# Pixels on partitions for the mixing, and the mixed image kept in SBUF by quarters, with a banded fp32 depthwise step

**Profile.** The page is one execution under the profiler, slowest core; times in us unless marked ns, Lnnn a source line. Parts: engine busy times, 40 slices in busy tenths (PEclk is TensorE's granted clock), DMA queues, the critical chain, the costliest instruction groups (busy, mean ns, idle before and its releaser), DMA issues.

```text
span 1368.0 us, 12946 instructions; the slowest of 8 cores (1351.1 to 1368.0 us)
## 1 busy us (share of the span) xinstructions
PE 1232.5 (90%) x4891; PEld 900.5 (66%) x4891; DVE 961.5 (70%) x845; ACT 649.5 (47%) x993; POOL 165.6 (12%) x294
## 2 busy tenths in 40 slices
PE   5998699999999999999999999987677486997996
PEld 4787577777777777777777777843223254675674
DVE  2676739898898898998998897855353143553696
ACT  4343335665666556566656644110001233565974
POOL 2111010100100100100101100001011011221221
PEclk9999899999999999999999999988779798998998
DMA  9999825657557657557657445959999999999786
GB/s 259 248 243 268 214 71 161 140 154 191 136 158 191 141 153 190 134 160 191 140 157 183 110 110 119 250 130 287 324 316 292 296 287 295 270 224 266 212 238 178
DMA packets 69868, 276.54 MB, mean 202 GB/s; under 512 B 9859, under 2 KB 26924, under 8 KB 51364
## 3 DMA queue, kind: packets, MB, share of 16 engines
q0 software_dynamic: 25952, 137.55, 39.5%
q1 hardware_dynamic: 43610, 135.10, 35.6%
q10 hardware_dynamic: 244, 3.06, 0.8%
HBM read 172.60 MB, written 103.07 MB: 202 GB/s over the span
## 4 chain that ended last, share of the span: by engine, by line
PE 70%; DMA 8%; issue 4%; DVE 3%; ACT 2%; SPq 0%; POOL 0%; POOLq 0%; ACTq 0%
PE banks L713 37%; PE banks L927 16%; PE banks L729 8%; PE banks L882 5%; DMA x<-v_x 3%; DMA v_x<-v 3%; DMA x_group_b<-x 2%; DVE v_sum_a L985 1%; PE banks L783 1%; DMA v_sum_b<-in_x 1%; PE banks L831 1%; ACT x_turned L1264 1%; PE banks L802 0%; PE banks L762 0%; ACT v_last_tap L1326 0%
## 5 line engine op out<-in xcount | busy, mean ns | idle before, releaser
L713 PE MATMUL banks<-x_moving,x_turned 128*128 128x480 f32 x3072 | 760.4, 402 | 21.2 <-ACT x_turned L1264 21.2
L713 PEld LDWEIGHTS banks<-x_moving,x_turned 128*128 128x128 f32 x3072 | 581.9, 190 | 179.2 <-issue 65.3
L985 DVE SCALAR_TENSOR_TENSOR v_sum_a<-v_rows_a,v_dw,v_sum_a 96x2048 f32<-96x2048 f32 (+1 forms) x120 | 266.7, 2222 | 43.3 <-ACT v_sum_a L1321 40.5
L985 DVE SCALAR_TENSOR_TENSOR v_sum_b<-v_rows_b,v_dw,v_sum_b 96x2048 f32<-96x2048 f32 x113 | 265.2, 2347 | 30.2 <-ACT v_sum_b L1321 27.4
L882 PE MATMUL banks<-v_in,out_w 96*96 96x512 f32 x216 | 117.2, 696 | 19.9 <-DMA v_in<-v 16.9
L729 PE MATMUL banks<-v_x,w_fold 96*96 96x512 f32 x256 | 131.3, 593 | 1.8 <-ACT v_rows_b L1301 1.2
L1301 ACT ACTIVATE v_rows_b<-banks,v_bias 96x512 f32<-96x512 f32 x64 | 43.7, 683 | 136.8 <-PE banks L729 136.8
L1301 ACT ACTIVATE v_rows_a<-banks,v_bias 96x512 f32<-96x512 f32 x64 | 43.7, 682 | 135.6 <-PE banks L729 135.6
L972 DVE TENSOR_TENSOR x_turned<-x_turned_raw,x_turned 128x1152 fp32r<-128x1152 f32 x64 | 86.2, 1348 | 24.3 <-ACT x_turned L1264 24.3
L1139 DVE TENSOR_TENSOR x_in<-banks,x_in 96x1024 f32<-96x1024 f32 x54 | 64.9, 1217 | 49.9 <-PE banks L882 49.9
L882 PEld LDWEIGHTS banks<-v_in,out_w 96*96 96x96 f32 x216 | 39.5, 189 | 87.5 <-issue 57.6
(11 more groups left out here) (236 smaller groups left out, 1223.2 us busy)
## 6 DMA issues: line engine op xcount, KB each, us to landing
x_turned_raw<-in_x_tiles SPq DMA_DIRECT2D x64, 576.0 KB, 6.7
v_x<-in_x POOLq DMA_DIRECT2D x48, 768.0 KB, 11.5
v<-v_last_tap POOLq DMA_DIRECT2D x30, 768.0 KB, 9.5
x_in<-in_x SPq DMA_DIRECT2D x27, 768.0 KB, 18.8
v_in<-v SPq DMA_DIRECT2D x27, 768.0 KB, 22.4
x<-x_in POOLq DMA_DIRECT2D x27, 768.0 KB, 13.3
v<-v_sum_b POOLq DMA_DIRECT2D x16, 768.0 KB, 7.4
v<-v_sum_a POOLq DMA_DIRECT2D x15, 768.0 KB, 7.4
```

What stands on the lines that cost most here:

```text
L713: ins = nc.tensor.matmul(bank(k)[:, 0:LAGN], xt[:, slot, start:start + 128], xm[:, first:first + 5, p * C:(p + 1) * C], start=(r == 0 and ...
L985: nc.vector.scalar_tensor_tensor(o, vb[u % 2][:, dy:dy + rows, dx:dx + W], v_dw[:, t:t + 1], o, ALU.mult, ALU.add).then_inc(v_tap, 1)
```

**Old kernel.**

| what | value |
|---|---|
| median time, slowest core | 1383.5 us (1383.36 to 1383.64) |
| profiled execution: its own time | 1369.77 us |
| profiled execution: span of the slowest core | 1368.0 us |
| PE / PEld / DVE / ACT busy | 1232.5 / 900.5 / 961.5 / 649.5 us |
| moved by DMA over the span | 276.54 MB, mean 202 GB/s |
| HBM read / written | 172.60 / 103.07 MB |
| PE matmuls of the first stage (L713) | 760.4 us busy |
| PE matmuls of the mixing (L882) | 117.2 us (from v_in) and 25.4 us (from the buffers named v_x) |
| DVE addition of x (L1139), 96x1024 | 1217 ns each |
| ACT eviction (L1455), 128x512 | 678 ns each |
| stages 250 to 750 us: PE, DVE busy of 250 us | 250.00 and 248.81, 224.01 and 222.59 us |

**Reference program.**

```python
def reference(x, ...):
    def _L0_conv_ref(x, qkv_w, qkv_dw_w, proj_w):      # 6 heads of 16 channels
        qkv = _conv(x, qkv_w, 'VALID')                 # 1x1, 96 -> 288
        qkv = _conv(qkv, qkv_dw_w, 'SAME', groups=288) # 3x3 depthwise
        q, k, v = jnp.split(qkv, 3, axis=1)            # each to (B, heads, 16, H*W)
        q = q / norm(q); k = k / norm(k)               # over the pixels
        attn = softmax(einsum('bhcn,bhdn->bhcd', q, k) * 16 ** -0.5)
        return _conv(einsum('bhcd,bhdn->bhcn', attn, v), proj_w, 'VALID')

    def _L1_conv_ref(x, w1, gamma, beta, mean, var, w2, b2, bias):
        h1 = mean(x, axis=(2, 3)) @ w1.T               # 96 -> 24
        h1 = sigmoid((h1 - mean) * rsqrt(var + BN_EPS) * gamma + beta)
        weight = (h1 @ w2.T + b2).reshape(B, 96, 3, 3) # one 3x3 filter per image and channel
        return depthwise_3x3_same(x, weight) + bias

    # _gn: group norm over 32 groups of 3 channels, no scale or shift
    x = x + _L0_conv_ref(_gn(x), ...)                  # this sum is called x1
    x = x + _L1_conv_ref(_gn(x), ...)
    return x                                           # x: (8, 96, 256, 256) float32
```

**Modification.** Mixing: v and x are stored and loaded so that a unit's v is the stationary operand, 128 pixels (64 columns x 2 rows) at a time, and a 97-row `out_w1` (the matrix and a row with the negative mean) is the moving one, with 96 columns; the result has pixels on partitions. Sixteen such fp32 matmuls make a unit. The sum with x, loaded as blocks of 128 x 1536, goes to one of two SBUF buffers, each a quarter of the image (8 units and one row pair), and no x1 goes to DRAM. Depthwise step: for each channel of each quarter VectorE makes a 128 x 128 band matrix (two, for two row shifts) and TensorE multiplies it in plain fp32 with 128 columns of x1, two matmuls for a channel; ScalarE evicts 128 x 128 with the bias, and four channels are stored as one 256 KB block in a layout that the host puts in order. The columns where two of the four 64-wide strips meet are mixed and filtered apart, with channels on partitions (12 columns in, 6 out). Nine units run ahead of the first channel; then every 12 channels one unit follows. The load ring holds 3 units, where it held 6. v gets an interleaved layout (row pairs) already in the first stage, so that the three middle taps of its depthwise step are two instructions each.

```diff
@@ -146,45 +146,83 @@
 
...
+CB = H // 2 // CHUNKS
+UB = U // 2
+NUNITS = NU + 1
+CU = NU // CHUNKS
+GC = 4
+NGROUPS = CHUNKS * C // GC
+NCHAN = CHUNKS * C
+V_RING = 3
+Y_RING = 4
+D_RING = 6
+LEAD = 4
 NV = TAPS + 2
-EDGE = NS - 1
-
-
...
+def last_events():
+
+    events = [("unit", u) for u in range(CU + 1)]
+    for k in range(CHUNKS):
+        for c in range(C):
+            events.append(("channel", k * C + c))
+            step = C // CU
+            if k + 1 < CHUNKS and c % step == step - 1 and c + 1 < C:
+                events.append(("unit", (k + 1) * CU + (c + 1) // step))
+            if c == EDGE_AT[k]:
+                events.append(("edge", k))
+            if c > EDGE_AT[k] and (c - EDGE_AT[k]) % EDGE_STEP == 0 and (c - EDGE_AT[k]) // EDGE_STEP < TAPS:
+                events.append(("tap", (k, (c - EDGE_AT[k]) // EDGE_STEP)))
+        if k + 1 < CHUNKS:
+            events.append(("unit", (k + 2) * CU))
     return events
...
+    v_dram = nc.dram_tensor("v", [C, H // 2 + 1, 2 * W], f32, kind="Internal").ap()
...
+        x1_even = sb("x1_even", [128, C, STRIPS, CB + 1], stack=x1_stage)
...
+        v_in = [sb(f"v_in_{n}", [K1, UB, 2 * W], stack=after_stage) for n in range(V_RING)]
+        x_in = [sb(f"x_in_{n}", [128, STRIPS * C * UB], stack=after_stage) for n in range(V_RING)]
...
+        x1_odd = sb("x1_odd", [128, C, STRIPS, CB + 1], stack=after_stage)
...
+        bands = [sb(f"bands_{n}", [128, 2, MC], stack=after_stage) for n in range(D_RING)]
         after_stage.close()
+        x1 = [x1_even, x1_odd]
...
 
             def load_unit(u):
 
-                i = u % IN_RING
-                if u >= IN_RING:
-
-                    sp.wait_ge(x1_added, (u - IN_RING + 1) * PIECES)
-                    sp.wait_ge(x1_stored[i], u // IN_RING * 16)
-                if u == IN_PAST:
-
-                    sp.wait_ge(v_made, NU * UP)
-                if u == IN_PAST + 1:
-
+                i = u % V_RING
+                if u >= V_RING:
+                    sp.wait_ge(mixed, halves_done("unit", u - V_RING))
+                    sp.wait_ge(v_edge_taken, u - V_RING + 1)
+                    sp.wait_ge(mixed_taken, halves_done("unit", u - V_RING))
+                if u < LATE:
+                    sp.wait_ge(v_stored[u % 2], (u // 2 + 1) * 16)
+                else:
                     sp.wait_ge(v_late_stored, 32)
-                for rows, src in ((x_in[i], x[0]), (v_in[i], v_dram)):
-                    sp.dma_start(rows[:, :], src[:, u * U:(u + 1) * U, :].rearrange("c h w -> c (h w)")).then_inc(
-                        in_loaded[i], 16)
...
-            def store_unit(u):
-                pool.wait_ge(x1_added, (u + 1) * PIECES)
-                r0 = u % (SR // U) * U
-                pool.dma_start(x1_dram[:, r0:r0 + U, u // (SR // U), :],
-                               x_in[u % IN_RING][:, :].rearrange("c (h w) -> c h w", w=W)).then_inc(
-                                   x1_stored[u % IN_RING], 16)
-
...
+            pool.wait_ge(pad_zeros, 3)
+            nc.gpsimd.memset(v_pad[0:C, :, 1], 0.0).then_inc(pad_zeros, 1)
+
+            for g in range(NGROUPS):
+                pool.wait_ge(y_kept, g + 1)
+                k, j = g // (C // GC), g % (C // GC)
+                pool.dma_start(out[k, j], ys[g % Y_RING][:, :, :].rearrange("p c n -> p (c n)")).then_inc(
+                    y_stored[g % Y_RING], 16)
...
+            step(nc.tensor.matmul(bank(3)[0:C, 4 * C:4 * C + 1], out_w, v_total[:, :], start=True, stop=True))
+            dve("sums1")
+            step(nc.tensor.matmul(bank(3)[0:K1, 3 * C:4 * C], fold[:, :], const_("avg_sum", C), start=True, stop=True))
+            dve("out_w1")
+            pe.wait_ge(pads, V_RING + 5)
+
+            def half_free(h):
+
+                if h >= 2:
+                    pe.wait_ge(mixed_taken, h - 1)
 
             def unit(u):
 
-                pe.wait_ge(in_loaded[u % IN_RING], (u // IN_RING + 1) * 32)
-                for n in range(u * PIECES, (u + 1) * PIECES):
-                    if n >= 2:
-                        pe.wait_ge(x1_added, n - 1)
-                    for q in range(PU):
-                        a = (n % PIECES * PU + q) * 512
-                        ins = nc.tensor.matmul(bank(n % 2 * PU + q)[0:C, :], out_w[:, :],
-                                               v_in[u % IN_RING][:, a:a + 512], start=True, stop=True)
-                    ins.then_inc(x1_made, 1)
+                if u < NU:
+                    pe.wait_ge(v_loaded[u % V_RING], (u // V_RING + 1) * 16)
+                if u in (0, NU):
+                    pe.wait_ge(pad_zeros, 1 if u == 0 else 4)
+                for h in range(2):
+                    half_free(HALF["unit", u] + h)
+                    for s in (2 * h, 2 * h + 1):
+                        cols = slice(s * 128, (s + 1) * 128)
+                        for j in range(blocks_in(u)):
+                            if u == NU or (u == 0 and j == 0):
+                                rows = v_pad[:, :, :].rearrange("c w a -> c (w a)")[:, cols]
+                            else:
+                                rows = v_in[u % V_RING][:, j, cols]
+                            ins = nc.tensor.matmul(bank(s)[:, j * C:(j + 1) * C], rows, out_w1[:, :], start=True,
+                                                   stop=True)
+                    ins.then_inc(mixed, 1)
+
...
+            def edge(q):
+
+                pe.wait_ge(v_edge_taken, min((q + 1) * CU, NU) + (q == CHUNKS - 1))
+                for h in range(2):
+                    half_free(HALF["edge", q] + h)
+                    a, n = edge_pairs(q, h)
+                    nc.tensor.matmul(bank(2 * h)[0:C, 0:n * 2 * NE], out_w,
+                                     ve[q % 2][:, a:a + n, :, :].rearrange("c p g n -> c (p g n)"), start=True,
+                                     stop=True).then_inc(mixed, 1)
 
...
-            def group(g):
-
-                i = g % 2
-                if g == 0:
-                    dve("taps_spread")
...
-                        pe.wait_ge(y_kept, n - 3)
-                    products = [(left, right, dx) for left, right in ((band_hi, xh), (band_lo, xh), (band_hi, xl))
-                                for dx in range(3)]
-                    for m, (left, right, dx) in enumerate(products):
-                        ins = nc.tensor.matmul(bank(4 + n % 4), left[i][:, dx, :],
-                                               right[i][:, 2 * q:2 * q + 2, dx:dx + W],
-                                               start=(m == 0), stop=(m == len(products) - 1))
-                    ins.then_inc(y_made, 1)
-
-            for u in range(HEAD):
-                unit(u)
-                if u in PE_STATS:
-                    stats_part(PE_STATS[u])
...
+            def channel(n):
+
+                k, c = n // C, n % C
+                g = n // GC
+                if c == 0:
+                    pe.wait_ge(mixed_taken, halves_done("unit", (k + 1) * CU))
+                pe.wait_ge(band_made, n + 1)
+                if n % GC == 0 and g >= 4:
+                    pe.wait_ge(y_kept, g - 3)
+                o = bank(4 + g % 4)[:, n % GC * 128:(n % GC + 1) * 128]
+                for shift in range(2):
+                    ins = nc.tensor.matmul(o, bands[n % D_RING][:, shift, 0:128],
+                                           x1[k % 2][:, c, :, shift:shift + CB], start=(shift == 0), stop=(shift == 1))
+                ins.then_inc(channel_made, 1)
+
+            for kind, n in LAST:
+                if kind == "unit":
+                    unit(n)
+                    if n in PE_STATS:
+                        stats_part(PE_STATS[n])
+                elif kind == "edge":
+                    edge(n)
+                elif kind == "channel":
+                    channel(n)
 
...
+                def add(made, rows):
+                    return nc.vector.scalar_tensor_tensor(made, rows, v_dw[:, t:t + 1], made, ALU.mult, ALU.add)
+
+                if u == NU:
+                    ins = add(o[:, 0, :, 0], near[:, dy // 2, :, dy % 2])
+                elif dy == 1:
+                    add(o[:, :, :, 0], near[:, 0:UB, :, 1])
+                    ins = add(o[:, :, :, 1], near[:, 1:UB + 1, :, 0])
+                else:
+                    ins = add(o.rearrange("c j w a -> c j (w a)"), pairs_of(vb[u % 2], dy // 2, dx))
+                ins.then_inc(v_tap, 1)
...
             def unit(u):
 
-                for n in range(u * PIECES, (u + 1) * PIECES):
-                    dve.wait_ge(x1_made, n + 1)
-                    a, size = n % PIECES * PU * 512, PU * 512
-                    b = n % 2 * PU * 512
-                    rows = x_in[u % IN_RING][:, a:a + size]
-                    nc.vector.tensor_tensor(rows, ps[0:C, b:b + size], rows, ALU.add).then_inc(x1_added, 1)
+                i, chunk = u % V_RING, u // CU
+                size = blocks_in(u)
+                dve.wait_ge(x_loaded[i], (u // V_RING + 1) * 16)
+                if u == 0:
```

(151 more changed lines are left out.)

491 lines of the change are left out of this document (216 added, 275 removed).

**Effect.** The edit saved 6.8% of the run time.

| | before | changed |
|---|---|---|
| median time, slowest core | 1374.6 us (10 runs) | 1283.2 us (11 runs) |
| ratio, with 95% interval | | 0.9325, 0.9278 to 0.9373 |
| profiled span, core 0 | 1366.8 us | 1271.2 us |
| first unit begins, core 0 | 903.2 us | 911.1 us |
| last stage, core 0 | 463.6 us | 360.1 us |

The forecast was 1300 us and 0.94 of the time then known; the change gave 0.9325. In a few runs of either kernel the cores of one die run at a lower clock; they are left out of every ratio.

A forecast was written before the change was run, and what follows sets the result against it. TensorE was to bound the last stage, with DMA limiting only ahead of the first channel: 50, 310, 4 and 15 us make some 380 us, 85 less than before, so 1383.5 us becomes 1300 us, range 1258 to 1348 us.

The forecast's parts named there:

- That the stage would turn from transfers to TensorE: Last stage: with x1's 50 of some 126 MB removed, DMA no longer limits except ahead of the first channel.
- The quarters of the image, 85 us each and 55 us for the last: Last stage: TensorE's channels with 8 units take 85 us a quarter, 55 us the last, 310 us in all.
- the pitch of a channel's record: Depthwise matmuls of the last stage: estimated at 140 ns a record, 1536 records, 215 us.
- The 35 ns: Old 128-wide, 288-column matmuls: 275 ns a record was read as some 35 ns above its 240 ns of columns.
- A unit's record: Mixing matmuls of the last stage: estimated at 115 ns a record, 1024 records, 118 us; a unit 3.7 us.
- The nine units ahead of the first channel and the statistics, 50 us: Head of the last stage: nine units, their loads at about 300 GB/s and the chain of statistics take 50 us.
- the limit that the forecast had named: Ahead of the first channel: DMA loads, at about 300 GB/s, were still expected to be the limit.
- The steps ahead of the first unit, 4 us: Chain ahead of the last stage's first unit: longer steps add 4 us.
- The split middle taps: First stage: doubled middle taps cost a few us at most, since TensorE fills that stage.
- Evictions and bands below TensorE: Last stage: VectorE (band products 0.35 us, additions about 1 us) and ScalarE (evictions 0.3 us) stay below TensorE.
- 15 us had been forecast for both: Last stage: waits for a channel's bands and the last store together take 15 us.
- The other side, that small matmuls would run at 190 ns a record, for about 1450 us: Channels and mixing: unhidden weight loads add 75 us to each, near 1450 us; chance of slower 0.05.

**Why the prediction was right, and where a term was off.**

**The main cause.** The kernel became 6.75% faster mainly because the mixed image x1 no longer goes to DRAM and back. The head of the old last stage was bound by its transfers: between 950 and 1150 us the queues were busy at 0.99 to 1.02 with 293 to 318 GB/s while TensorE worked 26 to 41 of 50 us. Behind it, up to 1300 us, TensorE worked 43 to 47 of 50 us at a DMA share of 0.85 to 0.93. With only that traffic cut (43 of its 50 MB) and all arithmetic kept, the old kernel took 0.953 of its time, 69 us less and 69% of the gain in the ratio (4.67 of 6.75 points). With only TensorE's work cut, by 71 us, two runs took 1367.8 and 1387.7 us beside 1372 to 1382 us before. With both cut it took 0.939.

**What makes up the rest is not shown.** Against the old kernel with little traffic, the changed one was shorter ahead of the first matmul of the second depthwise step (74.5 and 118.2 us from the first unit on, core 0) and hardly behind it (285.6 and 289.1 us). Ahead of it nine units run where 20 ran; the 11 others now run among the channels. The arithmetic is cheaper too, which makes room for them: in the last stage TensorE was busy for 339 us in place of 362 (350 with little traffic), though now for 74 us at half clock, and ScalarE for 121 us in place of 176, while VectorE stayed at 234 to 235. Neither the shorter lead nor the cheaper arithmetic was put in alone, so their shares stay open.

**That the stage would turn from transfers to TensorE: right.** In the quarters TensorE is busy for 76 of 78 and 74 of 75 us at a granted 0.97 to 1.00 with the DMA share at 0.62 to 0.82.

**The quarters of the image, 85 us each and 55 us for the last: too large.** A channel of the depthwise step is two small fp32 matmuls, and each of them shows as two records. On core 0 the channels of the first three quarters began at 985.6 and ended at 1208.5 us, 74 us each, and the last one's matmuls ended at 1255.1, 46 us later. The term that was mis-sized is the pitch of a channel's record, the time from one record's start to the next. The forecast had 140 ns, from records of the old kernel with a 128-wide stationary tile and 288 columns, whose busy time over their number, 6.6/24 us, lay 35 ns above their columns. Measured are 5.39 us for 48 records, 112 ns. The 35 ns were a misreading: the records come in bursts of six, and the busy time of a burst ends with the tail of its last record. In the timeline of the old kernel, core 0, a burst is busy for 1.65 us, but the next matmuls start 1.48 us after it, 247 ns a record:

```profile
887.41 1.65 PE L783 MATMUL banks<-ring_w,edge_cols 97*128 97x288 f32 x6
888.89 0.81 PE L762 MATMUL banks<-ring_sb 128*96 128x192 f32 x4
```

A unit's record was estimated at 115 ns and takes 3.55 us / 32 = 111 ns, though it has 96 columns and a channel's has 128. By its columns alone it would take some 81 ns (an estimate from the old mixing, 3.44 us for 8 records of 512 columns, 0.84 ns a column), and 96 columns with a stationary tile of 97 take 86 ns in the old kernel (26 records, 892.83 to 895.07 us). So a new stationary tile of 128 columns sets the pace of a unit's records. For a channel's records the load and the columns (108 ns by the same estimate) come to about the same, and at 288 columns the columns set it (242 and 247 ns). Adding an overhead to the time of the columns was the wrong form: the longer of the weight load and the columns sets the pitch. The Trainium skill, "TensorE: Matmul & The Clock Gate", section "LDWEIGHTS (loading the stationary operand)", gives a load time by columns of the stationary tile that comes to 107 ns for 128 (an estimate by that page); the pitch in the trace agrees at 2.4 GHz, with 111 and 112 ns, and not at 1.2 GHz, where it was 218 ns.

**The nine units ahead of the first channel and the statistics, 50 us: too small.** They took 74.5 us (911.1 to 985.6). The forecast let transfers set this stretch. In fact TensorE did, at half its clock: after the short chain of small steps, in which it paused for up to 1.87 us at a time, the granted clock fell from 1.00 to 0.50 and stayed there until the channels began, so that a unit took 7.1 us and not 3.55. The forecast had seen the lowered clock of the old stage and did not carry it into the new one. With those pauses filled by unused matmuls, the first four units ran at 1.00 on six of eight cores, and then TensorE waited 6.82 us for a load of v and fell again; the stretch took 69.4 us on core 0. So full clock in four of the nine units was worth 5 us, and there the loads were the limit that the forecast had named. On a core where 16 added wide matmuls brought the clock back, the stretch took 66.6 us, of which some 15 us were theirs; the other 51 us are close to the forecast's 50. As the added matmuls also gave the loads time, it stays open how short the stretch would be at full clock without them.

**The steps ahead of the first unit, 4 us: 8 us later on core 0.** The longer chain itself is 1 to 2 us of that (two new small matmuls, each with a pause of 0.35 us ahead of it). The rest came in the first 200 us, where the two kernels do the same work: TensorE was busy for 163.3 us and not 167.7. The first stage ended at 844 to 853 us on the cores before and at 850 to 856 us on six cores after, and runs of either kind differ by as much, so no cause is claimed.

**The split middle taps: nearly free, as forecast.** In the depthwise step of v two instructions of 1279 ns replace one of 2347 ns, 211 ns more for each of three taps of a unit, and between 200 and 852 us TensorE did 2713 records where it had done 2717.

**Evictions and bands below TensorE: right.** A band product took 425 ns, not 350, an eviction 368 ns, not 300, an addition 974 ns. TensorE was idle for 5.6 us ahead of its 1536 channel records, and 16 us passed between the last of them and the end, where 15 us had been forecast for both.

**The other side, that small matmuls would run at 190 ns a record, for about 1450 us: did not happen.** 190 ns is how long a weight load of 128 columns lasts in the records, not how far apart the loads are; they overlap each other and the matmuls. The sum landed closer than its terms, since two misses, 24.5 us too little ahead of the quarters and some 40 us too much in them, had opposite signs; that part is luck.

**What to carry to other kernels.**

Where the queues are busy at 1.0 and the engines are not, keep a tensor that is made and used once on chip, even if the layout that allows it makes the matmuls small: here 43 of some 126 MB gone were worth 4.7% by themselves. Price a small matmul from start to start, not by its busy time over the count; here the longer of its weight load and its columns fitted, not their sum. Price it also by the clock that its stretch will have. Cutting 71 us of work from an engine that waited for transfers bought no more than some 10 us here, if anything; cut the transfers first and look again which engine is next.

**What the runs showed of the hardware.**

- TensorE can have work without a gap and stay at 1.2 GHz: for 72 us on every core, at 218 ns for a record of 96 columns. The same matmuls held 2.4 GHz for over 200 us when they were mixed with channels of 128 columns, and on six of eight cores for 16 us when the pauses ahead had been filled. What went ahead of the fall, where a window shows it, was a pause or a row of matmuls with very few columns: pauses of 0.35 to 1.87 us, a wait of 6.82 us for a load, and on core 2 of the run with wide matmuls 18 records of one column in 1.6 us. The Trainium skill, "TensorE: Matmul & The Clock Gate", section "What's actually happening", says that the throttled state is the default and activity releases it; here that held once the channels or, on two cores of eight, wide matmuls came, and not in the 72 us of narrow matmuls before them.
- The weight load follows the clock: a record of 96 columns with a 128-column stationary tile took 111 ns at 2.4 GHz and 218 ns at 1.2 GHz.
- Copies from DRAM to DRAM put behind each load in its own queue made the landing of that kind of load 41.4 us and not 7.6.
